# Sorted rows of 2112 bytes, three gating groups and six input buffers in a routed feed-forward kernel

## The diff under test

- A row of `sorted_x` grows from 514 to 528 floats (2056 to 2112 bytes); the 14 new ones are zeros.
- The gating groups are token tiles 0 to 7, 8 to 11 and 12 to 15 instead of 0 to 7 and 8 to 15; the second group is picked and placed earlier in VectorE's order.
- The rows of the first group wait for their scatter in weight slot 0 instead of in eight other buffers; those of the other groups stay in slot 1. So the load of slot 0 now waits for the first group's scatters.
- The second half of the shared w1 is loaded early into `pt_hi` and `pt_lo`, for the first batch of the second half only; it is loaded a second time into `w` after slot 1 for the other three.
- The route has six input buffers instead of three; the three output buffers lie elsewhere.

In the diff `group(q)` gives a group's number of tiles and its slice; in the gating functions, left out here, the fixed group size is replaced by it.

```diff
 PIECES = 24
-ROW = D + 2
-GROUPS = 2
-GT = TOKENS // GROUPS
+ROW = D + 16
+STARTS = [0, 2 * NT, 3 * NT, TOKENS]
+GROUPS = len(STARTS) - 1
+GT = 2 * NT
 WCOLS = 2 * (1024 + 1024)
...
-def across(x, n=GT):
+def across(x, n):
     return x.rearrange("p (a e) -> p a e", a=1).to_broadcast([P, n, x.shape[1]])
+
+
+def group(q):
+
+    return STARTS[q + 1] - STARTS[q], slice(STARTS[q], STARTS[q + 1])
...
 OUT_BANK = [5, 6]
-RING = 3
-PER_SLOT = TILES // RING
-
-
-def ring_count(L, i):
-    return 16 * (PER_SLOT * L + i // RING + 1)
+RING = 6
+Y_RING = 3
+
+
+def ring_count(ring, L, i):
+
+    slot = i % ring
+    uses = (TILES - slot + ring - 1) // ring
+    return 16 * (uses * L + i // ring + 1)
...
         ge(pe, f.gelu_done, KH * s - KH + j + 1)
+        w = (m.pt_hi, m.pt_lo) if v == B else m.w
         for k in range(KD):
-            if b == 0 and j == 0 and k == 0:
+            if v in (0, B + 1) and j == 0 and k == 0:
                 pe.wait_ge(f.w1_in, 32 * (SHARED * L + v // B + 1))
+            if v == B and j == 0 and k == 0:
+                pe.wait_ge(f.w1b_in, 32 * (L + 1))
             at = slice(k * HF + j * P, k * HF + j * P + P)
-            last = product(nc, m.bank[j][:, :], m.w[HI][:, at], m.w[LO][:, at],
+            last = product(nc, m.bank[j][:, :], w[HI][:, at], w[LO][:, at],
                            m.xT[HI][:, b, k, :], m.xT[LO][:, b, k, :], k == 0, k == KD - 1)
...
     logits(3)
+    pe.wait_ge(f.y_added, NT * (s0 + 2))
+    rank(1)
     up(2, 2, 0)
...
     up(3, 3, 0)
-    pe.wait_ge(f.y_added, NT * (s0 + 2))
-    rank(1)
+    pe.wait_ge(g.placed, GROUPS * L + 2)
+    rank(2)
     up(3, 3, 1)
-    down(2, (0, 1, 2, 3), placed=2)
+    down(2, (0, 1, 2, 3), placed=3)
...
         if j == 0 and v == B + 2:
-            act.wait_ge(rt.y_done, i0 + TILES)
+            for i in range(TILES - Y_RING, TILES):
+                act.wait_ge(rt.y_stored[i % Y_RING], ring_count(Y_RING, L, i))
         nc.scalar.activation(m.hq[HI][:, slot, j, :], m.hid[:, j, :], ACT.Copy).then_inc(f.h_hi, 1)
...
         act.wait_ge(g.chain, CHAIN * (GROUPS * L + q) + RANKED)
-        for dst, tokens in m.tags[q]:
-            nc.scalar.activation(dst, m.meta[:, tokens, :], ACT.Copy).then_inc(g.tagged, 1)
+        n, at = group(q)
+        first = STARTS[q] % GT
+        nc.scalar.activation(m.rows[q > 0][:, first:first + n, D:ROW], m.meta[:, at, :], ACT.Copy).then_inc(g.tagged, 1)
...
     norm_tile(3, 3)
+    tag(1)
     logits(3)
...
     hidden(2, 1)
-    tag(1)
+    tag(2)
     hidden(3, 0)
...
     norm_tile(3, 3)
+    pick_vector(nc, dve, m, g, L, 1)
     add(1, (2, 3))
-    pick_vector(nc, dve, m, g, L, 1)
+    place_vector(nc, dve, m, g, L, 1)
     rest(2, 0)
+    pick_vector(nc, dve, m, g, L, 2)
     rest(2, 1)
-    place_vector(nc, dve, m, g, L, 1)
+    place_vector(nc, dve, m, g, L, 2)
     rest(3, 0)
...
             pool.wait_ge(n.newton, 5 * (B * r + b + 1))
-        nc.gpsimd.tensor_scalar(m.stage[i][:, 0:D], m.x[:, i, :], m.moments[:, b, t, 0:1], m.rstd[:, b, t:t + 1],
+        nc.gpsimd.tensor_scalar(m.rows[0][:, i, 0:D], m.x[:, i, :], m.moments[:, b, t, 0:1], m.rstd[:, b, t:t + 1],
                                 ALU.subtract, ALU.mult).then_inc(rt.restaged, 1)
     def scatter(i):
-        if i % GT == 0:
-            pool.wait_ge(g.placed, GROUPS * L + i // GT + 1)
-            pool.wait_ge(g.tagged, TAGS * L + (TAGS - 1 if i == 0 else TAGS))
+        if i in STARTS:
+            q = STARTS.index(i)
+            pool.wait_ge(g.placed, GROUPS * L + q + 1)
+            pool.wait_ge(g.tagged, GROUPS * L + q + 1)
             if i == 0:
                 pool.wait_ge(rt.restaged, GT * (L + 1))
-        rows = m.stage[i] if i < GT else m.rows[:, i - GT, :]
+        half = i // GT
         for k in range(2):
             nc.gpsimd.indirect_dma_start(xs_d, bass.IndirectOffsetOnAxis(ap=m.pos[:, k, i:i + 1], axis=0),
-                                         rows, None).then_inc(rt.scattered, 16)
+                                         m.rows[half][:, i % GT, :], None).then_inc(rt.scattered[half], 16)
...
         nc.gpsimd.indirect_dma_start(ys_d, bass.IndirectOffsetOnAxis(ap=m.ids[:, i % IDS:i % IDS + 1], axis=0),
-                                     m.yb[i % RING], None).then_inc(rt.y_stored[i % RING], 16)
+                                     m.yb[i % Y_RING], None).then_inc(rt.y_stored[i % Y_RING], 16)
...
     pool.wait_ge(m.filled, 32 * PIECES)
-    for i in range(2 * GT):
+    for i in range(TOKENS):
         scatter(i)
...
         scatter_out(i)
-
-
-TAGS = 7
...
     sp.wait_ge(a.av_done, B * H)
+    load_split(sp, ws, 2 * E + 2, whole, (m.pt_hi[:, 0:1024], m.pt_lo[:, 0:1024]), f.w1b_in)
     sp.wait_ge(m.bias_stored, 48)
     if L:
-        sp.wait_ge(rt.combined, 2 * TOKENS)
         sp.wait_ge(rt.w_ready, 48 * E)
+    sp.wait_ge(rt.scattered[0], 32 * GT * (L + 1))
     load_slot(0)
-    sp.wait_ge(f.up_done, KH * (s0 + B))
-    load_split(sp, ws, 2 * E + 2, whole, [t[:, 0:1024] for t in m.w], f.w1_in)
     sp.wait_ge(rt.tables_out, TABLES_OUT * (L + 1))
-    sp.wait_ge(rt.scattered, 32 * TOKENS * (L + 1))
+    sp.wait_ge(rt.scattered[1], 32 * GT * (L + 1))
     for i in range(RING):
+        if i == 2:
+            sp.wait_ge(f.up_done, KH * (s0 + B + 1))
         block = sp.value_load(m.tab[0:1, R_AT + i:R_AT + i + 1], min_val=0, max_val=BLOCKS - 1)
         load_rows(sp, m, rt, xs_d, i, block)
-    sp.wait_ge(n.turned, NT * (B * r + B))
     sp.wait_ge(rt.w_ready, 48 * (E * L + 1))
     load_slot(1)
+    load_split(sp, ws, 2 * E + 2, whole, [t[:, 0:1024] for t in m.w], f.w1_in)
     sp.wait_ge(f.y_done, NT * (s0 + B))
...
         load_slot(e)
-    for j in range(RING):
-        sp.wait_ge(rt.y_stored[j], 16 * PER_SLOT * (L + 1))
+    for i in range(TILES - Y_RING, TILES):
+        sp.wait_ge(rt.y_stored[i % Y_RING], ring_count(Y_RING, L, i))
     for b in range(B - 1):
...
         m.vw_raw = m.ctok[:, 2:4, :]
-        m.vw2 = pair("vw2", [P, D + 4])
+        m.vw2 = pair("vw2", [P, ROW])
         m.lt = [m.w_raw[0:2 * E, 1024:1536], m.xn[0:2 * E, 0, :]]
-        singles = [full(f"stage_{name}", name, slice(at, at + ROW))[:, :] for name, at in (
-            ("vw2_hi", 0), ("vw2_lo", 0), ("w_hi", 1024), ("w_lo", 1024))]
-        doubles = [full(f"stage_{name}", name, slice(0, 2 * ROW))[:, :] for name in ("pt_hi", "pt_lo")]
-        m.rows = full("rows", "arena", slice(SLOT, SLOT + GT * ROW))[:, :].rearrange("p (t n) -> p t n", t=GT)
-        m.stage = singles + [t[:, k * ROW:(k + 1) * ROW] for t in doubles for k in range(2)]
-        m.meta = sb("meta", [P, TOKENS, 2])
-        m.tags = [[(t[:, D:ROW].rearrange("p (a n) -> p a n", a=1), slice(i, i + 1)) for i, t in enumerate(singles)]
-                  + [(t.rearrange("p (a n) -> p a n", a=2)[:, :, D:ROW], slice(4 + 2 * i, 6 + 2 * i)) for i, t in enumerate(doubles)],
-                  [(m.rows[:, :, D:ROW], slice(GT, 2 * GT))]]
-        m.xs = [m.stage[4], m.stage[5], m.stage[1]]
-        m.yb = [t[:, 0:D] for t in (m.stage[6], m.stage[7], m.stage[0])]
+        singles = [full(f"row_{name}", name, slice(0, ROW))[:, :] for name in ("vw2_hi", "vw2_lo")]
+        doubles = [full(f"row_{name}", name, slice(0, 2 * ROW))[:, :] for name in ("pt_hi", "pt_lo")]
+        m.rows = [full(f"rows{i}", "arena", slice(i * SLOT, i * SLOT + GT * ROW))[:, :].rearrange("p (t n) -> p t n", t=GT)
+                  for i in range(2)]
+        m.meta = sb("meta", [P, TOKENS, ROW - D])
+        m.xs = singles + [t[:, k * ROW:(k + 1) * ROW] for t in doubles for k in range(2)]
+        m.yb = [full("yb0", "hq_hi", slice(1536, 2048))[:, :], full("yb1", "hq_lo", slice(1536, 2048))[:, :], m.w_raw[:, 1024:1536]]
         flat = [t[:, :, :, :].rearrange("p a k n -> p (a k n)") for t in m.hq]
```

More of the change, by code:

```diff
@@ L98, in count_constants @@
 def count_constants(nc, pool, m):
-    nc.gpsimd.memset(m.blank[:, 0:D], 0.0).then_inc(m.zeros_set, 1)
-    nc.gpsimd.memset(m.picked[:, GT, :], 0.0).then_inc(m.count_set, 1)
+    nc.gpsimd.memset(m.blank[:, :], 0.0).then_inc(m.zeros_set, 1)
+    nc.gpsimd.memset(m.picked[0][:, GT, :], 0.0).then_inc(m.count_set, 1)
+    nc.gpsimd.memset(m.picked[1][:, NT, :], 0.0).then_inc(m.count_set, 1)
+    nc.gpsimd.memset(m.meta[:, :, :], 0.0).then_inc(m.count_set, 1)
     nc.gpsimd.memset(m.need[:, :], 0.0).then_inc(m.count_set, 1)
@@ L105, in count_constants @@
     nc.gpsimd.memset(m.tri32, 0.0).then_inc(m.count_set, 1)
-    pool.wait_ge(m.count_set, 5)
+    pool.wait_ge(m.count_set, 7)
     nc.gpsimd.affine_select(out=m.tri32, in_=m.tri32, compare_op=ALU.is_ge, fill=1.0,
                             base=0, pattern=[[-1, P]], channel_multiplier=1).then_inc(m.count_set, 1)
-    pool.wait_ge(m.count_set, 6)
+    pool.wait_ge(m.count_set, 8)
     nc.gpsimd.tensor_copy(m.tri16[:, :], m.tri32).then_inc(m.count_set, 1)
-COUNT_SET = 7
+COUNT_SET = 9
 def norm_bank(m, r, b, t):
@@ L125, in normal_rows @@
     if r % 2 and b >= 2:
```

(83 more changed lines are left out.)

## The program it belongs to

```python
def _L0_ffn_ref(x, gate_w, w1, b1, w2, b2, shared_w1, shared_b1, shared_w2, shared_b2):
    xf = x.reshape(-1, D)                                # 2048 tokens, D = 512
    top_logits, top_idx = jax.lax.top_k(xf @ gate_w, 2)  # of E = 8 experts
    top_gates = jax.nn.softmax(top_logits, axis=-1)
    gates = jnp.sum(jax.nn.one_hot(top_idx, E) * top_gates[..., None], axis=1)
    h = gelu(jnp.einsum('nd,edh->neh', xf, w1) + b1)     # hidden 256
    out_e = jnp.einsum('neh,ehd->ned', h, w2) + b2
    routed = jnp.einsum('ne,ned->nd', gates, out_e)
    shared = gelu(xf @ shared_w1 + shared_b1) @ shared_w2 + shared_b2   # hidden 512
    return (routed + shared).reshape(B, S, D)
```

## The kernel as it stood

| what | value |
| --- | --- |
| median of three runs | 2593.08 us (2591.13 to 2594.33) |
| profiled execution, its own time | 2584.21 us |
| its span | 2582.6 us |
| PE busy | 2382.4 us (92%) |
| DVE busy | 1627.7 us (63%) |
| ACT busy | 1115.7 us (43%) |
| POOL busy | 621.8 us (24%) |
| mean DMA rate | 105 GB/s |
| first mixture layer, gate to end of route | about 1090 to 1369 us of the span |
| second mixture layer, last scatter to end | about 2320 to 2583 us of the span |

### Its profile

One profiled execution on the slowest core, in us unless ns is written; L12 is line 12 of the kernel. 1 busy time (PEld: TensorE's weight loads), 2 busy tenths in 40 slices (PEclk: granted clock), 3 DMA queues, 4 the chain that ended last, 5 costly groups with the idle time before them and its releaser, 6 DMA issues.

```text
span 2582.6 us, 41564 instructions
## 1 busy us (share of the span) xinstructions
PE 2382.4 (92%) x13138; PEld 2024.4 (78%) x13138; DVE 1627.7 (63%) x3756; ACT 1115.7 (43%) x2658; POOL 621.8 (24%) x520
## 2 busy tenths in 40 slices
PE   6999999999999999777989679999999999778896
PEld 5888888888888888656777458888888888656775
DVE  7555555555555555753445648888888888854446
ACT  4444444444444444422222136666666666522231
POOL 1111111111111111240211024444444444350220
PEclk9999999999999999888999789999999999898998
DMA  4424242424242424277655000000000000176655
GB/s 157 168 87 168 86 167 85 167 85 167 85 167 85 167 86 147 77 128 180 217 200 192 13 9 10 17 9 17 9 17 9 17 9 25 51 123 170 234 196 216
DMA packets 104881, 272.46 MB, mean 105 GB/s; under 512 B 8576, under 2 KB 9016, under 8 KB 100688
## 3 DMA queue, kind: packets, MB, share of 16 engines
q1 hardware_dynamic: 83056, 214.94, 23.9%
q0 software_dynamic: 11360, 37.30, 6.3%
q10 hardware_dynamic: 10368, 18.95, 2.4%
HBM read 128.69 MB, written 142.48 MB: 105 GB/s over the span
## 4 chain that ended last, share of the span: by engine, by line
PE 83%; DMA 6%; DVE 6%; POOL 2%; ACT 1%; issue 1%; SPq 1%; ACTq 0%; DVEq 0%; POOLq 0%
PE bank L73 25%; PE bank L74 24%; PE bank L75 24%; PE bank L303 5%; DMA stage_pt_hi<-sorted_x 4%; DMA sorted_x<-rows,pos 2%; PE bank L1199 2%; DVE x L1557 1%; POOL sorted_x L1585 1%; DVE stats L136 1%; DMA stage_vw_lo<-sorted_x 1%; PE bank L197 1%; DVE xT_lo L175 1%; PE bank L1213 1%; PE bank L1170 1%
## 5 line engine op out<-in xcount | busy, mean ns | idle before, releaser
L606 DVE SCALAR_TENSOR_TENSOR x<-bank,inv,x 128x512 f32<-128x512 f32 x512 | 361.9, 744 | 173.0 <-PE bank L75 170.9
L73 PE MATMUL bank<-xT_hi,w_hi 128*128 128x512 f32 x880 | 364.8, 415 | 70.1 <-DMA w_lo<-split_w 32.6
L616 DVE TENSOR_TENSOR hq_lo<-bank,hq_hi 128x512 fp32r<-128x512 f32 (+1 forms) x320 | 201.4, 637 | 279.5 <-ACT hq_hi L528 107.3
L74 PE MATMUL bank<-xT_lo,w_hi 128*128 128x512 f32 x880 | 358.9, 408 | 0.0
L75 PE MATMUL bank<-xT_hi,w_lo 128*128 128x512 f32 x880 | 353.6, 402 | 0.0
L494 ACT ACTIVATE s<-s,top 128x128 f32<-128x128 f32 (+3 forms) x512 | 282.0, 552 | 153.9 <-DVE top L598 153.9
L73 PEld LDWEIGHTS bank<-xT_hi,w_hi 128*128 128x128 f32 x880 | 171.7, 195 | 112.2 <-issue 40.6
L560 ACT ACTIVATE hq_hi<-bank 128x512 fp32r<-128x512 f32 x128 | 76.7, 599 | 387.5 <-PE bank L75 387.5
L73 PE MATMUL bank<-wo_hi,hq_hi 128*128 128x512 f32 (+1 forms) x576 | 232.4, 403 | 0.7 <-DVE xT_lo L175 0.7
L74 PE MATMUL bank<-wo_lo,hq_hi 128*128 128x512 f32 (+1 forms) x576 | 228.5, 397 | 0.0
L75 PE MATMUL bank<-wo_hi,hq_lo 128*128 128x512 f32 (+1 forms) x576 | 227.4, 395 | 0.0
(11 more groups left out here) (271 smaller groups left out, 5773.7 us busy)
## 6 DMA issues: line engine op xcount, KB each, us to landing
sorted_x<-blank SPq DMA_DIRECT2D x48, 1542.0 KB, 10.9
arena<-split_w SPq DMA_DIRECT2D x16, 2048.0 KB
split_w<-arena SPq DMA_DIRECT2D x48, 512.0 KB, 3.1
stage_pt_hi<-sorted_x ACTq DMA_DIRECT2D x48, 257.0 KB, 3.2
raw<-dram_wr SPq DMA_DIRECT2D x24, 512.0 KB, 5.8
w_raw<-dram_wa SPq DMA_DIRECT2D x16, 512.0 KB, 3.6
arrived<-routed_y SPq DMA_DIRECT2D x8, 1024.0 KB, 8.7
stage_vw_lo<-sorted_x ACTq DMA_DIRECT2D x24, 257.0 KB, 3.0
```

The lines of the kernel that those rows point to most:

```text
L73: nc.tensor.matmul(out, hi, mov_hi, start=first, stop=False)
L74: nc.tensor.matmul(out, hi, mov_lo, start=False, stop=False)
L606: nc.vector.scalar_tensor_tensor(out=xt, in0=m.bank[6 + t % 2][:, :], scalar=m.inv[:, b, t:t + 1], in1=xt, op0=ALU.mult, op1=ALU.add).then ...
L616: return nc.vector.tensor_tensor(out, bank, hi.bitcast(F32), ALU.subtract).then_inc(done, 1)
```

## Expected

The prediction took a DMA backlog, not TensorE, to bound each route's start; -20 for rows, +8 for loads, -20 for input buffers and -5 for the clock made -37 us: 2556 us, range 2528 to 2584.

## Timing with the edit

New time over old: 0.9753, so faster.

The changed kernel takes 2529.05 us (2521.58 to 2533.61); the kernel before took 2592.11 us beside it. The ratio is 0.9753, with a 95% interval of 0.9728 to 0.9778: 63 us faster. The two profiled executions differ by 56.8 us in span.

The account below looks back on a forecast made before the run.

Parts of the forecast that it names:

- DMA engines, not TensorE, bounded the start of a route: Ahead of each route: TensorE waits for routed rows while the DMA engines drain a backlog of scatters.
- the row length: Scatters ahead of each route: 2112-byte rows win back half the factor, about 10 us per layer, 20 in all.
- moved loads: Ahead of each route: slot 0's load comes behind the first scatters, second w1 copy leaves; 8 us back in all.
- the net of this term: Ahead of both routes: 20 us saved by longer rows, less 8 us given back for loads.
- the buffers: Within both routes: six input buffers instead of three hide 24.6 us of waits for rows; 20 us counted as saved.
- late weights of the next expert: Within the routes: weights now coming late keep 4 us of the 24.6 us of hidden waits.
- The clock's term: A faster clock after shorter waits: 5 us more saved.
- the early copy of the shared expert's w1: Ahead of the route: the 14.9 us wait for w_lo goes, but TensorE waits longer for rows; counted as nothing.
- the unfavourable case: Row length does nothing, slot 0 costs 12 us per layer, expert weights replace route waits: about 2610 us; slower 0.07.

## Afterwards

### Why the prediction had the direction right and the gain too small

The forecast was 37 us of gain, 2556 us, and 63 us were measured, 2529.05 us, close to the lower end of the forecast range.

**The main cause.** Two parts make the gain, each mostly in a stretch of its own. Rows of 2112 bytes end a backlog of scatters ahead of each route, and six input buffers remove waits and slow-clock time within the routes. With rows of 2056 bytes alone put back the kernel took 2550.93 us, 22 us more; with three buffers alone put back 0.9847 of the time before instead of 0.9753, 24 us more; with both put back 2589.84 us, 0.9993 (0.9977 to 1.001) of the kernel before. With the longer row alone the kernel before went to 0.989 of its time (0.986 to 0.9919). The three gating groups were never undone alone, so what they add beside the longer rows stays open.

**Right: DMA engines, not TensorE, bounded the start of a route.** Before, the last scatter landed 21.88 and 18.83 us after its issue. With rows of 2112 bytes no DMA moved from 5 us behind the last issue on. The row of 2056 bytes brought a landing of 23.87 us back, with the earlier groups and the early weights kept.

**Mis-sized: the row length was to win back half of the gap between 144 and 373 GB/s, 20 us, less 8 us for moved loads.** It won back all of it. By the packet records of the traces the 32 scatters' packets of the first layer took 55.3 us of all 16 engines at 2056 bytes, 8.42 MB, which is 152 GB/s; at 2112 bytes 22.2 us for 8.65 MB, which is 390 GB/s. In the second layer it was 52.5 and 22.2 us. That is 33 and 30 us of engine time saved, so the load of slot 0 also found room: 332 GB/s moved from 1136 to 1150 us while scatters and slot 0 overlapped, and no wait shows the 8 us charged for the moved loads. How far this reaches the end is then set by TensorE and the route's tables, which the chain now passes: with the shorter row put back the two stretches ahead of the routes grew by 16.1 and 9.3 us, 25 in all, against the 12 that the sum held for the net of this term.

By the same records a third of the packets made most of the difference, and not each row a little. Of the 4096 packets of two rows each in both layers, 1406 took over 400 ns at 2056 bytes, and these held 69% of the packets' time; at 2112 bytes only 2 took so long.

The Trainium skill's page "DMA: Bandwidth & Descriptors", section "How a descriptor splits into AXI transactions", says that a descriptor that starts at a multiple of 256 bytes becomes transactions of 256 bytes and one for the remainder, and that one with another start begins at the multiple below it. By that a row of 2056 bytes would be eight and a remainder of 8 bytes, a row of 2112 eight and a remainder of 64; as an estimate from the page's count, nine for either row also at the other starts that rows have in a tensor that itself starts at such a multiple, so the two would cost about the same. The measured 55.3 against 22.2 us differ by 2.5 times, and the measurement decides.

It isn't the length alone, nor the starts or the last 8 bytes alone: the blank fills, which write rows of the same lengths at the same starts in DRAM, one behind another and from SyncE's queue, took 10.9 us for 1542 KB before and 10.8 us for 1584 KB after, and of their packets of one row each about 0.1% took over 200 ns at either length. What makes scattered rows of 2056 bytes slow, on the side of DRAM or of SBUF, stays open, and 2112 was the only other length tried.

**Right in mechanism, short in size: the buffers.** 24.6 us of TensorE's waits for rows within the routes were to go, 4 of them kept by late weights of the next expert, and 5 us were given to the clock. TensorE's idle time in the routes fell by 17.5 us instead of 20: the waits for rows went, but the second route gained 6.1 us of waiting for an expert's slot. The clock's term was the one too small: the same 940 matmuls per route took 160.57 and 157.36 us busy before and 153.03 and 154.35 us after, 10.5 us less, with the granted clock up from 0.94 to 0.99 and from 0.96 to 0.98. Before, the waits for rows in the first route ended at 1247.9, 1271.0, 1294.6, 1319.1 and 1342.6 us, and stretches of 3.4 us at the lower of the two clocks (1.2 GHz) began at 1247.5, 1271.4, 1295.3, 1319.2 and 1343.1 us. Not every wait had one: none followed the wait of 2.6 us that ended at 2454.2 us in the second route. After the change the first route runs at 2.4 GHz from 1174.7 us to its end. In all the routes gave 28.2 us, and 37.0 us against a second trace of the kernel before.

**Half right: the early copy of the shared expert's w1 was counted as nothing, since TensorE would only wait longer for rows.** The runs with short rows fit that: with rows of 2056 bytes put back and the early copy kept, TensorE waited 13.1 us for its first rows, against 6.2 us with the longer row. Once scatters drain quickly, TensorE's own work leads to the route: with the copy late again its load was on the chain and the first route started at 1180.6 instead of 1172.0 us. The time rose to 0.9768 from 0.9753 with overlapping intervals, so its size isn't settled.

**Not foreseen: the traces' base.** The execution of before that was profiled took 2584.21 us, its median was 2592 us. The traces show 56.8 us, the medians 63. A second profiled execution of the same kernel took 2600.3 us, half of its 16 us more in the second route, so a sum from rows of one trace carries such a difference with it. Some 5 us of the traces' difference lie in the first attention, which the changed kernel and its variants pass faster with either row length, and which the kernel before doesn't pass faster with the longer rows; its cause stays open.

**Not added up rightly: the unfavourable case.** With a start of the route 12 us later in each layer and no gain elsewhere, 2593 us become 2617 and not about 2610.

### What to carry to other kernels

When rows are scattered by indirect DMA, look at the queue's share of time beside its bytes: here scatters of rows of 2056 bytes moved at 152 GB/s, and 56 more bytes per row made it 390. When the chain shows a DMA landing 20 us after its issue while the DMA engines are busy (a share of 0.84 here), look at what a packet costs; once that had fallen, the load that seemed to get in the way showed no wait. And waits of 1.6 to 3.1 us that come back about every 24 us can cost more than themselves where TensorE's clock falls behind them: here 17.5 us of idle time went with 10.5 us of slower matmuls.

### What was not expected of the hardware

Around GpSimd's scatters, a signal of TensorE can reach the waiting engine long after the matmul's record ends. In the profile after, this is the last product of the fourth batch's logits and the copy that waits for it (timeline):

```profile
1124.14 0.40 PE L1190 MATMUL bank<-xT_lo,gw 128*16 128x512 f32 x1
...
1133.43 0.59 ACT L1368 ACTIVATE xn<-bank 16x512 f32<-16x512 f32 x1 [10.46 <-remote]
```

The product ends at 1124.5 us and the copy starts 8.9 us later, with nothing else to wait for that the profile shows. Seven of the eight traces have it in both layers, by 3.3 to 10.5 us, with either row length and in the kernel before too; only the first trace of before is free of it. In 13 of these 14 layers the copy started 1.4 to 3.8 us after the start of GpSimd's last issue for its first eight tiles, as here behind the issue at 1131.47 us; that the issues hold the signal back isn't shown by that. The Trainium skill's page "TensorE: Matmul & The Clock Gate", section "The cost: per-tile semaphore tail", gives a tail of 26.3 ns for each increment; the delay of 8.9 us here is over 300 times that, so that isn't the reason. What holds the signals back stays open. It costs the changed kernel too, since its copy of the fourth batch's logits and its second group's places wait for them.
